# A decoder layer on one core: the probability-value product of a pair in one piece, and bias terms spread unevenly over its four units

**Trace summary.** The page is one execution under the profiler, slowest core; times in us unless marked ns, Lnnn a source line. Parts: engine busy times, 40 slices in busy tenths (PEclk is TensorE's granted clock), DMA queues, the critical chain, the costliest instruction groups (busy, mean ns, idle before and its releaser), DMA issues. The chain is left out here.

```text
span 3737.5 us, 80917 instructions
## 1 busy us (share of the span) xinstructions
PE 3615.7 (97%) x32334; PEld 3360.9 (90%) x32334; DVE 3233.2 (87%) x5405; ACT 2841.6 (76%) x4495; POOL 1015.7 (27%) x1129
## 2 busy tenths in 40 slices
PE   5889999999999999999999999999999999999998
PEld 4779999999999999999999999999999999999975
DVE  7889899898898899989898989989889989987557
ACT  4668878788787877887787878878777877877543
POOL 1332222232232323322232222223222232221003
PEclk7789999999999999999999999999999999999999
DMA  7888878778777878878787877878777887874100
GB/s 187 171 164 171 152 146 165 151 155 162 155 149 156 161 149 164 154 156 157 155 151 158 157 151 154 163 152 160 155 151 154 161 154 153 156 131 96 40 14 6
DMA packets 236214, 541.67 MB, mean 145 GB/s; under 512 B 27840, under 2 KB 89792, under 8 KB 235840
## 3 DMA queue, kind: packets, MB, share of 16 engines
q0 software_dynamic: 151776, 432.06, 64.1%
q1 hardware_dynamic: 84064, 104.44, 9.4%
HBM read 99.15 MB, written 5.24 MB: 28 GB/s over the span
## 5 line engine op out<-in xcount | busy, mean ns | idle before, releaser
L448 POOL DMA_DIRECT2D sums<-relu x1024 | 904.2, 933 | 2365.9 <-DVE relu L1011 1546.6
L890 ACT ACTIVATE probT<-banks 128x512 f32<-128x512 f32 (+1 forms) x2048 | 938.5, 515 | 635.9 <-PE banks L494 635.5
L670 PE MATMUL banks<-ctxT,qk_sb 128*128 128x400 f32 (+1 forms) x6144 | 1250.6, 352 | 4.3 <-DVE nmA L1239 3.6
L670 PEld LDWEIGHTS banks<-ctxT,qk_sb 128*128 128x128 f32 x6144 | 1091.0, 189 | 8.9 <-DVE nmA L1239 4.7
L494 PE MATMUL banks<-ident,prob 128*128 128x128 f32 (+1 forms) x6848 | 959.3, 279 | 16.9 <-ACT product L864 4.4
L1006 DVE SCALAR_TENSOR_TENSOR sums<-relu,slope,sums 128x1601 f32<-128x1601 f32 x497 | 932.9, 1877 | 0.0
L879 ACT ACTIVATE prob<-prob,nm 128x1601 f32<-128x1601 f32 x512 | 840.4, 1641 | 78.4 <-DVE nm L1239 75.5
L1239 DVE CUSTOM_DVE_ANT_0 prob<-banks,sums 128x1200 f32<-128x1200 f32 x512 | 719.4, 1405 | 203.4 <-PE banks L670 114.0
L494 PEld LDWEIGHTS banks<-ident,prob 128*128 128x128 f32 (+1 forms) x6848 | 789.3, 142 | 116.5 <-issue 47.6
L836 ACT ACTIVATE relu<-dist,neg_knot 128x1601 f32<-128x1601 f32 x512 | 841.0, 1643 | 42.9 <-DVE sums L1006 32.2
L705 PE MATMUL banks<-probT,value 128*64 128x128 f32 (+1 forms) x13312 | 783.6, 274 | 17.6 <-DVE xcur L1196 17.4
(11 more groups left out here) (158 smaller groups left out, 1970.7 us busy)
## 6 DMA issues: line engine op xcount, KB each, us to landing
sums<-relu POOLq DMA_DIRECT2D x512, 400.5 KB, 5.6
sums<-relu POOLq DMA_DIRECT2D x512, 400.0 KB, 4.2
dist<-in_fside SPq DMA_DIRECT2D x16, 1601.0 KB, 8.9
wpair<-products SPq DMA_DIRECT2D x128, 128.0 KB, 2.7
maskb<-in_mask SPq DMA_DIRECT2D x16, 800.5 KB, 6.2
ctxT_in<-in_ctxT SPq DMA_DIRECT2D x16, 800.5 KB, 5.9
wpair<-in_wv SPq DMA_DIRECT2D x128, 64.0 KB, 3.4
wo<-in_wo SPq DMA_DIRECT2D x256, 32.0 KB, 3.1
```

What stands on the lines that cost most here:

```text
L448: nc.gpsimd.dma_start(sums[:, parity, BY_DMA, lo:hi], buf[:, lo:hi], accum_op=ALU.add).then_inc(added[i], 16)
L670: last = mat(psum[:, 3 * c + i, 0:z - a], qk_sb[:, parity, qp, k % 2, (k // 2) * P:(k // 2 + 1) * P].bitcast(F32R), ctxT[:, s % 2, cp, a:z ...
L890: last = fun(probT[0:m, (u - 1) % 2, ts[0]:ts[-1] + 1, :], psum[0:m, 4 + g % 2, 0:len(ts) * P].rearrange("p (t q) -> p t q", q=P), ACT.Copy)
```

**Starting point.**

- median of 3 runs: 3744.01 us (3741.64 to 3744.8)
- the profiled execution's own time: 3739.29 us, span 3737.5 us
- PE busy: 3615.7 us, 97%
- DVE busy: 3233.2 us, 87%
- ACT busy: 2841.6 us, 76%
- probabilities times values, L705, 13312 records of 128 columns: 783.6 us busy, 274 ns mean of one
- transposes, L494: 959.3 us busy
- scores, L670, records of 400 columns: 1250.6 us busy
- ACT copies of transposes, L890: 938.5 us busy, 515 ns mean of one

**Reference program.**

```python
q = einsum('bfd,dnh->bfnh', x, Wq) * H ** (-0.5);  k, v = ...   # 16 heads of 64, 256 queries, 1601 keys
hbias = relu(dist[..., None] @ Wth + bth)                       # 32 terms per element
qs_bias = (hbias @ Wto + bto)[..., 0]
w = softmax(einsum('btnh,bfnh->bnft', k, q) + bias + qs_bias[:, None])
out = einsum('bnft,btnh->bfnh', w, v)
return einsum('bfnh,nhd->bfd', out, Wo)
```

**Patch.** The product of probabilities and values of a pair is one task, PV, with 256 columns in place of twice 128, in the second unit of the next pair; `probT` holds both halves of the queries. QK moves from the second unit to the end of the first, and its copy by VectorE stands right behind the addition of the second unit. ScalarE copies V2 in the first unit, and in the second its exponential stands ahead of the copies. The four bias terms of a pair that VectorE adds go one to the first unit, two to the second, one to the third, none to the fourth; the terms made for the DMA stay one per unit.

```diff
     if G >= 1:
-        slots[1].append(("PVb", G - 1))
+        slots[1].append(("PV", G - 1))
         slots[2].append(("O", G - 1))
-    slots[3].append(("PVa", G))
...
-    return [[("V2", G)], [("QK", G + 1)], [("V0", G + 1)], [("V1", G + 1)]]
+    return [[("V2", G), ("QK", G + 1)], [], [("V0", G + 1)], [("V1", G + 1)]]
...
+TERMS_IN = ((0,), (1, 2), (3,), ())
...
-        probT = sb("probT", [P, 2, TT, P])
+        probT = sb("probT", [P, 2, TT, FT, P])
...
-                        last = mat(psum[h * HD:(h + 1) * HD, 6, 0:P], value[0:m, at % 2, t, h * HD:(h + 1) * HD],
-                                   probT[0:m, h, t, :], start=(t == 0), stop=(t == TT - 1))
+                        last = mat(psum[h * HD:(h + 1) * HD, 6, 0:S], value[0:m, at % 2, t, h * HD:(h + 1) * HD],
+                                   probT[0:m, h, t].rearrange("p f c -> p (f c)"), start=(t == 0), stop=(t == TT - 1))
...
                     for task in tasks7:
-                        bank7(task)
+                        if task[0] != "QK":
+                            bank7(task)
                     if turns:
                         unit_turn(s, u, (2, 3), p, k)
+                    for task in tasks7:
+                        if task[0] == "QK":
+                            bank7(task)
...
-                    last = fun(probT[0:m, (u - 1) % 2, ts[0]:ts[-1] + 1, :],
+                    last = fun(probT[0:m, (u - 1) % 2, ts[0]:ts[-1] + 1, (u - 1) // 2 % 2, :],
...
-                    elif k == 1:
-                        value_copy("V2", G)
...
-                        bias_relu((s + 1) * HID + u, k % 2, dist[:, (s + 1) % 2], slice(0, 1))
+                        for i in TERMS_IN[k]:
+                            bias_relu((s + 1) * HID + 4 * p + i, i % 2, dist[:, (s + 1) % 2], slice(0, 1))
+                    if k == 1:
+                        unit_exp(s, u, k, p % 2)
                     if turns:
                         unit_copy(s, u, (0, 1), p, k)
...
+                    if k == 0:
+                        value_copy("V2", G)
...
-                    unit_exp(s, u, k, p % 2)
+                    if k != 1:
+                        unit_exp(s, u, k, p % 2)
...
-                    last = v.tensor_copy(outT[:, int(name == "PVb"), :], ps[:, 0:P])
+                elif name == "PV":
+                    last = v.tensor_copy(outT[:, :, :].rearrange("p f c -> p (f c)"), ps[:, 0:S])
...
                     unit_add(s, u, k)
+                    if k == 1 and G < GROUPS - 1:
+                        copy_qk(G + 1)
...
-                        bias_term(n, k % 2, u == 0, [0], (s + 1) % 2)
+                        for i in TERMS_IN[k]:
+                            bias_term((s + 1) * HID + 4 * p + i, i % 2, 4 * p + i == 0, [0], (s + 1) % 2)
...
                         make_term(n, k % 2, slot)
-                    if k == 1 and G < GROUPS - 1:
-                        copy_qk(G + 1)
```

More of the change, by code:

```diff
@@ L76, in bank7_slots @@
         return [[("V2", G)], [], [], []]
-    return [[("V2", G)], [("QK", G + 1)], [("V0", G + 1)], [("V1", G + 1)]]
-DRAIN6 = [("PVb", GROUPS - 1), ("O", GROUPS - 1)] + [(name, STEPS - 1) for name in ("XN2", "H0", "H1", "Y")]
+    return [[("V2", G), ("QK", G + 1)], [], [("V0", G + 1)], [("V1", G + 1)]]
+DRAIN6 = [("PV", GROUPS - 1), ("O", GROUPS - 1)] + [(name, STEPS - 1) for name in ("XN2", "H0", "H1", "Y")]
 ALL6 = [("XN1", 0)] + [t for G in range(GROUPS) for slot in bank6_slots(G) for t in slot] + DRAIN6
@@ L231, in build @@
         hmask = sb("hmask", [P, SH])
-        flatT = probT[:, :, :, :].rearrange("p a b c -> p (a b c)")
+        flatT = probT[:, :, :, :, :].rearrange("p a b f c -> p (a b f c)")
         flatV = value[:, :, :, :].rearrange("p i a b -> p (i a b)")
@@ L724, in pair @@
                     turns = G > 0 or k > 0
-                    by_halves = mains and mains[0][0][0:2] == "PV"
+                    by_halves = mains and mains[0][0] == "PV"
                     if by_halves:
@@ L767, in _ @@
             for task in DRAIN6:
-                if task[0] == "PVb":
+                if task[0] == "PV":
                     both_pv(task, groups_turned(STEPS, 0))
@@ L1187, in copy6 @@
                     last = experts_scores(tiles_done(name), bank)
-                elif name in ("PVa", "PVb"):
-                    last = v.tensor_copy(outT[:, int(name == "PVb"), :], ps[:, 0:P])
+                elif name == "PV":
+                    last = v.tensor_copy(outT[:, :, :].rearrange("p f c -> p (f c)"), ps[:, 0:S])
                 elif name == "O":
```

**Outcome.** Change in run time: +5.2%.

The kernel after takes 3936.24 us (median of 4 runs, 3935.7 to 3936.44) against 3743.52 us before (median of 4): a ratio of 1.052, 95% interval 1.0506 to 1.0533, 193 us slower. The profiled execution has a span of 3934.6 us. TensorE's mean granted clock is 0.982 in it and 0.981 in that of the kernel before, so the clock has no part in the difference.

A forecast was written before the change was run, and what follows sets the result against it. The prediction took TensorE to bound the steady part; per pair -0.3 + 0.65 + 0.2 + 0.4 = +0.95 us, over 90 pairs +86 us, giving 3830 us, range 3730 to 3895.

The forecast's parts named there:

- The joined product wins about 0.3 us a pair: PV product: one piece in place of two half-products of 3.06 us saves about one start and drain, 0.3 us per pair.
- The relu of the first unit starts 2.4 to 3.1 us into it, and the copies and transposes queue behind: First unit, ScalarE: relu starts at least 2.4 us in, about 3.1 if VectorE is 0.7 late, against 2.1 before.
- The lower bound: First unit's relu: starts at least 7.0 - 4.6 = 2.4 us in, with VectorE's addition 2.06 us after its scores.
- 0.65 us for that wait and 0.2 us for QK behind V2's copy: First unit: copies and transposes queued behind the relu cost 0.65 us per pair; QK behind V2's copy adds 0.2 us.
- 0.4 us in the second unit, where nothing separates the transposes: Second unit: copies begin 0.62 us after the product, about 0.5 us each, so TensorE waits 0.4 us per pair.
- Other work fills the waits in a quarter of the pairs, so 90 count: Of 120 pairs with bias terms, a quarter have other TensorE work filling such waits; 90 pairs count, +86 us.
- The other side, that the uneven terms let both engines arrive early: No new wait opens; 128 pairs keep 0.3 to 0.4 us each, about 3700 us; faster by over 0.2%: chance 0.18.
- 0.95 us by forecast: Sum per pair of first unit, second unit and joined product: -0.3 + 0.65 + 0.2 + 0.4 = +0.95 us.

**Why the prediction was right in its direction and too small.**

The main cause of the 193 us: TensorE now waits for ScalarE to copy the transposes out of their two banks, 162.2 us in the whole kernel against 4.2 us before, in two places of a pair.

One is the first unit. With its half of the product gone, the fourth unit ahead of it takes TensorE 4.50 us in place of 7.64. Its exponential starts only 1.93 us sooner (5.09 us after the unit's scores in place of 7.02), because it now waits for VectorE's addition, which begins 2.83 us after the scores in either kernel. So ScalarE comes some 1.2 us later to the copies, the relu and the next copies in the first unit, and TensorE's last transposes, which need those copies, start 5.50 us into that unit in place of 4.28. The other place is the second unit, where with QK moved away nothing separates the transposes any more.

Putting QK and its copy back alone brought 101 us (3834.95 us against 3936.24) and took away the second unit's wait. The rest is the first unit's: with QK back its sum over all pairs is still 142 us above that of the kernel before (780.7 against 638.7), while the other three units together are 47 us below theirs, which leaves about the 93 us by which that kernel is still slower than the one before (3834.95 against 3741.76 in that session).

The first unit's delay goes with the joined product: with QK back it is 6.27 us long with the uneven terms and 6.28 us with one term in each unit, but 5.06 us, as before the change, when the uneven terms stand alone beside two half-products. With QK back and the relu and its term moved from the first unit into the second, the first fell to 5.53 us, so about 0.7 us of the delay hang on the relu and the rest on the fourth unit's own late copies. The bias terms have a part in it: in the last step, which adds none, the fourth unit is just as short (4.50 us), but its addition begins 2.07 us after its scores in most pairs, and with QK back the first unit takes 4.72 us, against 4.71 us in that step of the kernel before. No run lengthened the fourth unit while the product stayed joined, so the part of the length itself is read from these comparisons and from the traces. Nor did a run put V2's copy, or the second unit's exponential, back in its old place by itself.

Point by point:

- **The joined product wins about 0.3 us a pair.** Right in kind, a little less in size: 5.77 us against twice 2.99, so 0.21 us. The Trainium skill's Perfetto Trace Analysis, section Optimizing Tensor Performance, has larger matmuls as the more efficient ones; the trace agrees, with 746.8 us busy against 783.6.
- **The relu of the first unit starts 2.4 to 3.1 us into it, and the copies and transposes queue behind.** Right as a mechanism, but the relu came later than either bound: 3.34 us in, where it was 2.11 before. The lower bound took the 2.06 us from the scores to VectorE's addition from a first unit. The addition of the fourth unit, the one that counts, began 2.83 us after its scores, and the trace of the kernel before already had it so (1005.33 against 1002.49): the late VectorE was the usual case and not the worst one. The Trainium skill's Perfetto Trace Analysis, section Per-engine timelines, calls ScalarE's and VectorE's queues strict FIFO; the trace fits this, as the two copies, which stand behind the relu in the program, start at 1533.65, as the relu of 1532.13 ends, while TensorE waits 0.60 us for the first.
- **0.65 us for that wait and 0.2 us for QK behind V2's copy.** This step failed in size, and it is the largest miss in a pair: beyond QK's own 0.86 us the first unit grew by 1.32 us (from 5.06 to 7.24). With QK back it was still 1.21 us longer than before (6.27), so the late ScalarE cost about 1.2 us where the sum had 0.65, and QK's new place 0.11 us where it had 0.2. The sum took the middle of a relu that is 0.3 and one that is 1.0 us later; it was 1.23 us later. The forecast also had no wait before the first half of the transposes, 0.51 us for the fourth unit's own copies. While the relu holds up the second half this adds nothing to the unit, but it is what stays when the relu is gone (5.53 us against 5.06).
- **0.4 us in the second unit, where nothing separates the transposes.** Right as a mechanism and under-sized: 0.61 us. With QK back between them the wait was gone.
- **Other work fills the waits in a quarter of the pairs, so 90 count.** Wrong. At 1.58 us for a usual pair, 193 us stand for 122 pairs. The first unit lost as much in the third pair of a step as in the others (7.04 us against 4.85), and only in the fourth pair half a microsecond less (6.48 against 4.83). By the medians of whole pairs over the 15 steps with bias terms, four pairs of a step lost 1.6 to 1.7 us, and the fourth 1.1 us. The first lost nothing (27.4 us against 27.6), not because other work filled its waits, but because its third and fourth units had been longer before (6.02 and 8.92 us, now 5.37 and 4.53). Against that, the seventh lost 2.3 us and the eighth 3.2 us, as VectorE, later than before, added waits there (a second unit of 11.09 us in the seventh, where others have 10.15 and the kernel before had 7.83; a fourth unit of 6.13 us in the eighth, where others have 4.51).
- **The other side, that the uneven terms let both engines arrive early.** Beside the joined product they gain 14 us (with QK back, 3834.95 us against 3848.97 with one term in each unit), nowhere near enough.

A pair thus cost 0.95 us by forecast and 1.58 us measured: 0.56 us more for the late ScalarE, 0.21 us more in the second unit and 0.09 us less won by joining, less 0.09 us at QK and 0.14 us by which the fourth unit shrank beyond its half-product. The pairs that this stands for were 90 by forecast and 122 measured: 86 us against 193.

**What to carry to other kernels.**

Where a tuned loop hides one engine's chain behind another's long piece, moving that piece to save a start and a drain takes the cover away with it: compare the shortened stage with the whole chain (add, exponential, copies) that runs beside it, before counting the gain, and read the chain's times from the stage where it runs: the addition that counted began 2.83 us after its scores, the one whose rows were read 2.06 us. A piece that looks free to move may be the separator that gives a copy its time; here the place of one 0.86 us product and of its copy was worth 101 us. And when an engine's queue is late, moving one instruction back in it can hand the lateness to the next engine: the relu behind the copies won 100 us in one unit and kept 14.

**What the runs showed of the hardware.**

The product of two heads on 64 columns of weights each runs two at a time. In the trace of the kernel after its 52 records of 256 columns over 64 start in pairs, the two of a pair 7 ns apart and the next pair 0.216 us after the last, 5.77 us in all. In QK single records of 256 columns over 128 follow each other after 0.216 us too, so two narrow records take the time of one wide one. The Trainium skill's TensorEngine Tiling (Array Packing), section Key Properties, has it that different tiles can load and multiply in parallel; these rows agree. Joining two such products into one of double width therefore saved only the 52 records fewer, 0.21 us or 4 ns for each.
